# Which attention heads compute their scores in strips of 32 keys

## The diff under test

`IN_STRIPS` goes from 5 to `H // 2`, which is 8. Heads 5, 6 and 7 now compute their scores in matmuls of 128 keys, and their value products come in pairs of chunks.

```diff
-IN_STRIPS = 5
+IN_STRIPS = H // 2
```

## The program it belongs to

```python
qkv = (x @ Wqkv + bqkv).reshape(B, L, 3, n_heads, head_dim)
q, k, v = (qkv[:, :, 0], qkv[:, :, 1], qkv[:, :, 2])
scores = jnp.einsum('bqhd,bkhd->bhqk', q, k) / math.sqrt(head_dim)
bias = -jnp.abs(pos[None, :] - pos[:, None]).astype(jnp.float32)
scores = scores + slopes[None, :, None, None] * bias[None, None]
probs = jax.nn.softmax(scores, axis=-1)
out = jnp.einsum('bhqk,bkhd->bqhd', probs, v).reshape(B, L, D)
```

## Where the time went without the edit

| | |
|---|---|
| median of 3 runs | 1107.38 us (1102.01 to 1108.44) |
| the profiled execution, time | 1107.38 us |
| the profiled execution, span | 1105.6 us |
| PE busy | 1035.5 us (94%) |
| ACT busy | 822.8 us (74%) |
| DVE busy | 434.4 us (39%) |
| ACT L975, exponentials, x504 | 665.4 us, 1463 ns each |
| PE L931, scores, x8390 | 454.0 us, 306 ns each |
| PE L955, value products, x7228 | 448.7 us, 340 ns each |

### Its profile

One profiled execution on the slowest core, in us unless ns is written; L12 is line 12 of the kernel. 1 busy time (PEld: TensorE's weight loads), 2 busy tenths in 40 slices (PEclk: granted clock), 3 DMA queues, 4 the chain that ended last, 5 costly groups with the idle time before them and its releaser, 6 DMA issues. The chain is left out here.

```text
span 1105.6 us, 38348 instructions
## 1 busy us (share of the span) xinstructions
PE 1035.5 (94%) x16912; PEld 678.4 (61%) x16912; DVE 434.4 (39%) x1016; ACT 822.8 (74%) x832; POOL 304.1 (28%) x454
## 2 busy tenths in 40 slices
PE   7999899999999999999899999999969379999996
PEld 4555565566577584875555766857558236666665
DVE  4778234453243232234334623324236711111163
ACT  3564799999999999999799999999945255111154
POOL 2333022122112121121221521211420063654442
PEclk9999899999999999999899999999989679999998
DMA  5765312221211121214132221210216155544473
GB/s 160 226 197 167 110 49 79 56 66 58 69 58 48 49 65 38 55 44 112 65 79 55 53 71 50 64 55 15 84 32 231 61 134 174 125 114 112 110 278 122
DMA packets 76519, 104.71 MB, mean 95 GB/s; under 512 B 13743, under 2 KB 62525, under 8 KB 76349
## 3 DMA queue, kind: packets, MB, share of 16 engines
q1 hardware_dynamic: 65708, 87.94, 25.9%
q0 software_dynamic: 6080, 9.06, 4.0%
q10 hardware_dynamic: 4560, 5.19, 1.5%
HBM read 66.49 MB, written 31.48 MB: 89 GB/s over the span
## 5 line engine op out<-in xcount | busy, mean ns | idle before, releaser
L975 ACT ACTIVATE prob<-ps 128x1536 f32<-128x1536 f32 (+4 forms) x504 | 665.4, 1463 | 30.1 <-PE ps L931 28.4
L931 PE MATMUL ps<-q_stack,k_stack 99*32 99x128 bf16 (+18 forms) x8390 | 454.0, 306 | 14.8 <-ACT prob L975 6.7
L955 PE MATMUL ps<-prob,v_head 128*32 128x128 f32 (+7 forms) x7228 | 448.7, 340 | 1.0 <-DVE prob L986 0.9
L931 PEld LDWEIGHTS ps<-q_stack,k_stack 123*32 123x32 bf16 (+3 forms) x8390 | 240.8, 97 | 183.1 <-ACT prob L975 104.8
L955 PEld LDWEIGHTS ps<-prob,v_head 128*32 128x32 f32 x7228 | 253.3, 110 | 68.6 <-issue 6.4
L986 POOL TENSOR_TENSOR prob<-prob,near_bias 128x128 f32<-128x128 f32 x256 | 125.2, 493 | 539.5 <-ACT prob L975 539.2
L986 DVE TENSOR_TENSOR prob<-prob,near_bias 128x128 f32<-128x128 f32 x256 | 83.8, 334 | 439.4 <-ACT prob L975 439.2
L1004 DVE RECIPROCAL o_rec<-o_den 128x128 f32<-128x128 f32 x128 | 113.0, 922 | 0.6
L1671 PE MATMUL ps<-xeT,w 128*128 128x512 f32 x224 | 99.7, 603 | 0.8 <-ACT xeT L1703 0.7
L1685 PE MATMUL ps<-w,hT 128*128 128x256 f32 x448 | 97.8, 379 | 0.0
L1749 ACT ACTIVATE hT<-ps 128x512 f32<-128x512 f32 x28 | 16.7, 596 | 108.6 <-PE ps L1671 108.5
(11 more groups left out here) (166 smaller groups left out, 582.7 us busy)
## 6 DMA issues: line engine op xcount, KB each, us to landing
qk_parts<-split SPq DMA_DIRECT2D x32, 384.0 KB, 3.0
w<-L_ffn_experts_inter_dram SPq DMA_DIRECT2D x7, 1024.0 KB, 6.2
w<-n_L_ffn_experts_out_dram SPq DMA_DIRECT2D x7, 1024.0 KB, 9.6
q_stack<-qk_parts SPq DMA_DIRECT2D x31, 192.0 KB
k_stack<-qk_parts SPq DMA_DIRECT2D x31, 192.0 KB
z_rows<-v SPq DMA_DIRECT2D x8, 516.0 KB, 3.4
xin<-in_L_attn_x_dram ACTq DMA_DIRECT2D x8, 512.0 KB, 4.6
heads<-o_out SPq DMA_DIRECT2D x128, 32.0 KB, 2.4
```

The source lines that it names most:

```text
L931: mm = pe.matmul(ps[k:k + keys, SLOT_BANKS * (c % 2) + bank, col:col + z - a], k_st[n % STACKS][0:rows, kb * P + k:kb * P + k + keys], q_s ...
L955: mm = pe.matmul(ps[32 * g:32 * g + 32, 6 + n % 2, column:column + width * times], vh[n % 2][:, kb, :], moving, start=g not in begun, stop ...
L975: act.activation(prob[:, c % RING, 0:at + z - a], ps[:, bank:bank + SLOT_BANKS, :].rearrange("p c n -> p (c n)")[:, 0:at + z - a], ACT.Exp ...
```

## Expected

ScalarE's exponentials were taken to set the pace, with TensorE falling behind in heads 5 to 7. From 1107.38 us, 92 chunks at about 0.1 us each add 9 us; forecast 1117 us, range 1108 to 1126.

## On the chip

Slower: a run takes 1.2% more time than it did.

| | before | after |
|---|---|---|
| median | 1104.7 us (1100.47 to 1108.44, 4 runs) | 1117.92 us (1116.06 to 1119.56, 4 runs) |
| ratio | 1 | 1.012, 95% interval 1.0074 to 1.0168 |
| span of the profiled execution | 1105.6 us | 1114.3 us |
| ACT waits for PE's scores | 28.4 us in 50 waits | 36.5 us in 77 waits |

The changed kernel is slower by 1.2%. TensorE's granted clock was 1.00 (2.4 GHz) during heads 5, 6 and 7 of both batches in both profiled executions, so the clock is no part of what these heads lose.

A forecast was written before the change was run, and what follows sets the result against it.

The forecast's parts named there:

- The order in pairs: Heads 5 to 7: scores and values would take turns in pairs of chunks, as in head 4; no separate price given.
- ScalarE sets the pace before the change, TensorE just keeps up: After head 4, exponentials run without a gap, 1.32 us each; TensorE, nearly always busy, interleaves strips with value products.
- Wide scores and values take turns: Heads 5 to 7, like head 4: about 1.6 us of scores, then 1.3 to 1.7 us of values per pair.
- The price of a pair: Two chunks in heads 5, 6 and 7 would take 3.05, 2.9 and 2.85 us, wider bands having fewer cuts.
- The base of the sum: Present pace of a pair, 2.8 us entry-averaged or 2.65 in the body; loss about 0.1 us a chunk, 9 us.
- Weight loads and issues saved could put TensorE ahead: Rival in heads 5 to 7: part of the roughly 1 us gaps per item goes, about 1103 us; over 1% faster 0.06.
- Nothing behind hides the loss: Attention is one chain of exponentials, so the whole 9 us over 92 chunks of heads 5 to 7 would show.

## Review

### Why the prediction was right in direction and short in one term

The main cause of the outcome is that wide score matmuls and the value products of 32 columns do not run side by side on TensorE. In the body of heads 5, 6 and 7 two chunks then take TensorE 3.1 to 3.2 us on average, where ScalarE's two exponentials take 2.64 us, and TensorE takes over as the engine that sets the pace. Two numbers show it. With the score matmuls left as wide and as many, but computing half their columns (so that the attention of these heads is wrong), the kernel took 1103.65 us, as before the change (ratio 1.0002, interval 0.9986 to 1.0018): the loss is TensorE's work. And with wide scores alone, the value products left in the order of before, it took 1124.07 us against 1103.09 us: the width makes that work longer. The order in pairs, which the change brings too, is a second cause that does not simply add to the first; its prices stand below.

- *ScalarE sets the pace before the change, TensorE just keeps up.* Right. Before, the 12 exponentials of head 5 ran without a gap, and a chunk of values and of scores in strips (matmuls of 32 keys) took TensorE 1.31 us, which is the pace of the exponentials. After, the first six exponentials of head 5 still ran without a gap, and then there was one ahead of every pair; in heads 6 and 7 ahead of most. TensorE waited twice for an exponential early in head 5 (0.38 and 0.28 us), and no more behind that.
- *Wide scores and values take turns.* Right, and it goes by width. The Trainium skill, page "TensorEngine Tiling (Array Packing)", section Key Properties, says that changing the tiling mode drains TensorE, and that different tiles can load weights and multiply in parallel. The traces agree: with scores of 128 keys and value products one by one, a chunk took 1.54 to 1.56 us, against 1.31 us in strips; with 64 keys it took 1.57 us, so half the width bought nothing. By an estimate from the durations of single matmuls the columns alone are 1.26 us, which leaves about 0.3 us for the turn there and back. That the array is emptied in that time is the page's account; the runs show the price, and that both widths tried beside 32 pay it.
- *The price of a pair.* This is the term that was mis-sized. For pairs of chunks in heads 5, 6 and 7 the prediction put 3.05, 2.9 and 2.85 us, on the ground that wider bands have fewer cuts. Over the whole of each head in the first batch, gaps included, ScalarE took 3.02, 3.04 and 2.97 us a pair, against 2.73, 2.69 and 2.68 us before the change. So head 5 was sized well, and the fall towards heads 6 and 7 hardly came: they grew by 2.6 and 2.8 us, where the predicted prices give about 1.6 us each. Inside the heads, once the first pairs were through, TensorE's pairs were longer still: 3.19, 3.17 and 3.08 us from start to start. The scores did shorten, to about 1.5 us mostly; but the value products of a pair stayed at 1.5 to 1.86 us. They go mostly by the fullest of their four column groups and not by the number of matmuls: 0.86 us for a chunk with 384 columns in each group, in 4 matmuls or in 8, and 1.07 us with 512 in one. The two pairs of head 7 whose value products have 768 columns in every group took 2.87 and 3.04 us, those around them 3.07 to 3.25 us. By the kernel's plan of columns, the value products that fall between the scores of heads 5, 6 and 7 have 392, 512 and 656 columns more in the fullest groups than in the mean group; at 1.64 ns a column that is an estimate of 0.6, 0.8 and 1.1 us a head, some 5 us in all for both batches. Strips probably hide this, since a group that is done can go on to its next scores.
- *The base of the sum.* The prediction weighed its prices against two paces, 2.8 and 2.65 us a pair, and took about 0.1 us a chunk, 9 us. Its own prices over the 46 pairs give 5 us against the first and 12 us against the second; against the 2.68 to 2.73 us that the trace shows for whole heads they give 10 us. The loss was 13.2 us between the medians (the six heads grew by 13.0 us in the traces). That the predicted 1117 us met the measured 1117.92 us is in part luck: it started from 1107.38 us, while the kernel before had a median of 1104.7 us beside the changed one, and 1103.09 us in 14 later runs.
- *The order in pairs.* The prediction took pairs as part of the regime and gave them no price of their own. They have one, and its sign depends on the width:

| heads 5 to 7 | values one by one | values in pairs |
|---|---|---|
| scores of 32 keys | 1103.09 us (before) | 1111.26 us |
| scores of 128 keys | 1124.07 us | 1117.92 us (after) |

With strips, pairs cost 8.2 us: two chunks of scores in a row wait for the PSUM banks, and then the exponentials wait behind two chunks of values. With wide scores they halve the number of turns, and the kernel is 6 us faster with them than without (the intervals of the ratios, 1.0074 to 1.0168 and 1.0163 to 1.0224, just touch; the last cell of the table was timed beside a kernel before of 1104.7 us, the others beside one of 1103.09 us). Width alone costs 21 us; the changed kernel gets part of it back. Taken the other way round, pairs first, width adds only 5 to 7 us, and there the intervals overlap (1.0034 to 1.0107 and 1.0074 to 1.0168). So the loss can't be split into a share of the width and a share of the order.
- *Weight loads and issues saved could put TensorE ahead.* This way to a faster kernel, which the prediction named and held less likely, did not come: the changed kernel has 1542 score matmuls fewer, and its weight loads of scores are down from 240.8 to 216.5 us busy, and it is slower. With scores of 64 keys there are 514 score matmuls more than with 128 keys, and the two kernels took 1125.42 and 1124.07 us, the same within their intervals.
- *Nothing behind hides the loss.* Right. The six heads grew by 13.0 us, and the median by 13.2 us. The interval of the ratio allows 8 to 19 us, so that they agree so closely is in part chance.

How these 13 us divide between the turns and the uneven column groups is argued from the periods of single chunks, not shown by a run that evens out the groups.

### What to carry to other kernels

Where two streams of matmuls alternate on TensorE and one works in column groups of 32, try the other in the same width, even at four times the instructions. Here that was worth 21 us over 92 chunks, with the order of the products left alone; the likely reason is that each column group then goes from one stream to the next on its own. Look at the timeline of TensorE for blocks that start well before the last one ended (0.65 us apart, each 0.9 us long) against blocks that hardly do (0.77 us apart, each 0.85 us long, for the same work), and compare the sum with the time of the engine that follows. A loss appears only where the sum passes that engine's time, and then a change of order is judged together with the width, since it may help with one and hurt with the other.

### What the runs showed of the hardware that was not expected

- Score matmuls of 64 keys beside value products of 32 columns cost as much as those of 128 keys: 1125.42 against 1124.07 us. Their blocks started 0.78 us apart and took 0.85 us each, as with 128 keys, so a score matmul that covers half of the column groups overlapped no better with what ran in the others.
- A block of value products in four column groups takes at least as long as its fullest group: 0.43 us at 128 columns in each, 0.85 and 0.86 us at 384 in each, 1.07 us at 480, 512, 288 and 256, which are 1536 columns in all, as 4 x 384 are. The number of matmuls (4, 6 or 8) made no difference by itself, but the order seems to: three blocks with 384 columns in each group, whose plan puts the only product of one group last, after three to another group, took 0.94, 0.97 and 1.03 us.
